# A graph network's first propagation layer: ten sums opened at once, and twelve products of zeros before them

### What is the reference?

```python
def _L0_gnn_ref(x, edge_index, W_in, b_in, W_out, b_out):
    row, col = (edge_index[0], edge_index[1])        # N = 3125 nodes, 50000 edges
    h = x @ W_in + b_in                              # 64 features
    deg = jax.ops.segment_sum(jnp.ones(row.shape[0], dtype=h.dtype), row, num_segments=N)
    deg_inv_sqrt = jnp.where(deg > 0, jax.lax.rsqrt(jnp.maximum(deg, 1.0)) * jnp.where(deg > 0, 1.0, 0.0), 0.0)
    edge_weight = deg_inv_sqrt[row] * deg_inv_sqrt[col]
    acc = h
    cur = h
    for _ in range(NUM_LAYERS):                      # 3
        msgs = cur[col] * edge_weight[:, None]
        cur = jax.ops.segment_sum(msgs, row, num_segments=N)
        acc = acc + cur
    final = acc / (NUM_LAYERS + 1)
    return final @ W_out + b_out
...
x = x + _L0_gnn_ref(relu(layernorm(x)), ...)
x = x + _L1_gnn_ref(relu(layernorm(x)), ...)         # 64 edge types, 16 bases
```

### What was edited?

In layer 1 (`layer == 0`), the ten sums of the first two blocks are all open at once: as each part of u arrives, TensorE adds its products to all ten, with `start=False`, onto the zeros that the counting stage left in banks 0 to 5; each sum has its 192 columns in half a bank of its own. The later blocks and layers are unchanged. Between the degrees and the first of these sums TensorE makes twelve products of zeros with 512 columns into bank 6.

```diff
@@ -66,6 +66,7 @@
 HALF = S // 2
 RING = 4
 IOTA_BANK = 7
+IDLE_MM = 12
 CRING = 6
 COEF_BANK = 6
 SIXTH, SIXTH_SHIFT = 10923, 16
@@ -1037,6 +1038,10 @@
                 last = add_degrees(k)
             last.then_inc(deg_done, 1)
 
+            pe.wait_ge(coef_cp, CT_TURNS)
+            for _ in range(IDLE_MM):
+                pe.matmul(ps[:, COEF_BANK, :], zb, zw, start=True, stop=True)
+
             def turn_acc(b):
 
                 pe.wait_ge(acc_done, b + 1)
@@ -1067,16 +1072,25 @@
                     if got >= 2:
                         pe.wait_ge(prop_read, got - 1)
 
-                    def sums(i, lo, hi):
+                    def sums(i, lo, hi, onto_zeros=False, b=b, got=got):
                         m = STARTS[b] + i
                         at = (got % 2) * 1536 + i * SLOT
                         for k in range(lo, hi):
                             ins = pe.matmul(psf[:, at:at + PART], CT[:, k, m * P:(m + 1) * P], u[:, k, :],
-                                            start=(k == 0), stop=(k == NG - 1))
+                                            start=(k == 0 and not onto_zeros), stop=(k == NG - 1),
+                                            skip_group_check=onto_zeros)
                         if hi == NG:
                             ins.then_inc(prop_done, 1)
 
-                    if b == 0:
+                    if layer == 0 and b == 0:
+                        for part in range(NB):
+                            pe.wait_ge(u_ready, part + 1)
+                            for early in range(2):
+                                for i in range(SIZES[early]):
+                                    sums(i, STARTS[part], STARTS[part + 1], True, early, early)
+                    elif layer == 0 and b == 1:
+                        pass
+                    elif b == 0:
                         for part in range(NB):
                             pe.wait_ge(u_ready, layer * NB + part + 1)
                             for i in range(0, SIZES[b], 2):
```

### Where does the old version spend its time?

One profiled execution on the slowest core, in us unless ns is written; L12 is line 12 of the kernel. 1 busy time (PEld: TensorE's weight loads), 2 busy tenths in 40 slices (PEclk: granted clock), 3 DMA queues, 4 the chain that ended last, 5 costly groups with the idle time before them and its releaser, 6 DMA issues.

```text
span 1008.6 us, 27165 instructions
## 1 busy us (share of the span) xinstructions
PE 805.6 (80%) x5567; PEld 581.8 (58%) x5571; DVE 737.5 (73%) x2438; ACT 357.0 (35%) x708; POOL 443.6 (44%) x532
## 2 busy tenths in 40 slices
PE   3667776767896999999449889988888889887876
PEld 2522232222454999999337667666666667555545
DVE  7979999999764554435437777777677778888884
ACT  0502457788883000002324454444343332222100
POOL 2013323223000000011177777777777777777772
PEclk9789989899875999999759999999999999999998
DMA  4012345566442000012682212221211122212122
GB/s 120 1 38 81 104 116 129 139 152 156 116 107 51 2 1 2 1 33 77 199 251 52 55 52 52 52 52 52 53 53 52 52 52 52 54 53 52 52 52 83
DMA packets 64847, 73.24 MB, mean 73 GB/s; under 512 B 12803, under 2 KB 53178, under 8 KB 64666
## 3 DMA queue, kind: packets, MB, share of 16 engines
q1 hardware_dynamic: 48362, 37.30, 13.7%
q0 software_dynamic: 16432, 35.29, 13.3%
HBM read 43.85 MB, written 8.22 MB: 52 GB/s over the span
## 4 chain that ended last, share of the span: by engine, by line
PE 37%; DVE 23%; issue 14%; DVEq 9%; POOL 8%; DMA 6%; SPq 2%; ACT 1%; POOLq 0%; ACTq 0%
PE ps L1074 14%; PE ps L1141 12%; POOL CT L564 8%; PE ps L999 5%; DMA CT<-h_dram,src_col 5%; DVE ohbuf L761 5%; DVE CT L880 4%; DVE CT L883 2%; DVE u L761 2%; DVEq L883 2%; PE ps L1121 2%; DVEq L123 2%; DVE coef_sum L732 2%; DVEq L880 1%; DVE ohbuf L756 1%
## 5 line engine op out<-in xcount | busy, mean ns | idle before, releaser
L564 POOL DMA_INDIRECT CT<-h_dram,src_col x391 | 369.8, 946 | 125.2 <-issue 97.2
L1141 PE MATMUL ps<-CT 128*128 128x256 f32 x1180 | 306.0, 408 | 64.2 <-DVE CT L880 32.9
L1141 PEld LDWEIGHTS ps<-CT 128*128 128x128 f32 x1180 | 205.9, 193 | 158.9 <-issue 140.3
L883 DVE SCALAR_TENSOR_TENSOR CT<-ps,dlP,CT 128x256 f32<-128x256 f32 x580 | 279.4, 482 | 4.5
L880 DVE COPY CT<-CT 128x128 f32 x590 | 146.9, 249 | 121.7 <-PE ps L1141 62.6
L1282 ACT COPY CT<-ps 128x256 f32<-128x256 f32 x200 | 77.8, 389 | 310.3 <-PE ps L1141 306.3
L999 PE MATMUL ps<-ohbuf 128*128 128x400 bf16 x395 | 119.1, 384 | 35.7 <-DVE ohbuf L761 14.1
L1221 ACT CAST stage<-ps 128x800 bf16<-128x800 f32 x100 | 82.4, 824 | 95.0 <-PE ps L999 94.6
L1074 PE MATMUL ps<-u,CT 128*128 128x192 bf16 x1250 | 108.0, 249 | 6.3 <-DVEq L811 6.3
L519 POOL DMA_DIRECT2D u<-types_dram x49 | 32.7, 672 | 181.1 <-PE ps L1007 167.1
L1074 PEld LDWEIGHTS ps<-u,CT 128*128 128x128 bf16 x1250 | 104.6, 99 | 8.6 <-DVEq L811 7.8
(11 more groups left out here) (173 smaller groups left out, 652.7 us busy)
## 6 DMA issues: line engine op xcount, KB each, us to landing
CT<-stage SPq DMA_DIRECT2D x200, 100.0 KB, 3.2
u<-types_dram POOLq DMA_DIRECT2D x49, 128.0 KB, 3.5
CT<-h_dram,src_col POOLq DMA_INDIRECT x391, 2.5
coef_dram<-coef_out POOLq DMA_DIRECT2D x49, 64.0 KB, 3.6
CT<-coef_dram SPq DMA_DIRECT2D x1, 3048.0 KB, 10.8
out<-CT SPq DMA_DIRECT2D x4, 256.0 KB
ohbuf<-x SPq DMA_DIRECT2D x3, 320.0 KB, 3.7
x_dram<-ohbuf SPq DMA_DIRECT2D x3, 320.0 KB, 2.4
```

The lines of the kernel that those rows point to most:

```text
L564: pool.indirect_dma_start(out=gring[:, (j + 1) % GRING, :], out_offset=None, in_=h2_dram, in_offset=bass.IndirectOffsetOnAxis(ap=src_col[: ...
L883: dve.scalar_tensor_tensor(kpair[:, u, :, :], nodes.unsqueeze(1).broadcast_to([P, BASES, WIN]), dl, coef_flat[:, ds(tiles * -BASES + NT * ...
L1141: pe.matmul(ps[:, ds(summed.place(counts[u][0], RING), 1), 0:WIN * BASES], gpair[:, u, :], kpair[:, u, :, :].rearrange("p b d -> p (b d)") ...
```

### How long did it take before?

| | |
|---|---|
| time, median of 3 runs | 1011.59 us |
| the profiled execution | 1010.13 us, span 1008.6 us |
| TensorE matmul / weight load busy | 805.6 us (80%) / 581.8 us |
| VectorE / ScalarE / GpSimd busy | 737.5 / 357.0 / 443.6 us |
| mean granted TensorE clock | 0.935 of full speed |
| matmuls of the propagation (L1074) with tile u | 1250, 108.0 us busy, mean 249 ns |

### What was expected?

VectorE's parts of u, then TensorE, were taken to bound the stretch; after the change TensorE alone, with 250 matmuls in 20.8 us. The third block starts 3.3 us earlier and all behind it follows: 1008.2 us, range 1006.0 to 1011.0.

### Did it help?

Change in run time: -0.4%.

The changed kernel takes 1008.13 us (median of 6 runs, 1006.64 to 1009.44), the kernel before beside it 1012.06 us: the ratio is 0.996, with a 95% interval of 0.995 to 0.997. That is 3.9 us less, where the forecast was 3.4 us less (1008.2 us, against a median before of 1011.59 us from three runs). Measured again in another session it was 1008.80 us against 1011.81 us, ratio 0.9972 (0.9962 to 0.9982).

A forecast was written before the change was run, and what follows sets the result against it.

The forecast's parts named there:

- VectorE's last part of u set the end before: First two blocks: TensorE waited for u until 331.39 us before; with the change its 250 matmuls, 20.8 us, set the end.
- The sum of the stretch: Degrees to third block: true matmuls start at 321.5 us, end at 342.3; third block at 343.1 instead of 346.45.
- the 0.44 to 0.46 scaled from 172 ns a matmul: Twelve 512-column products of zeros at the low clock: 0.44 to 0.46 us each, about 5.4 us together.
- one new wait: Third block's start: first block closes only 0.8 us ahead of the second, while VectorE's three reads take 1.6 us.
- The way to the other side: Zeros don't raise the clock: first 20 or so matmuls at 172 ns, gain about 1.4 us, possibly 1012.5 us; no separate chance.
- Everything behind it moves by the same amount: All stages behind the third block's start follow TensorE and shift by the same 3.3 us.

The follow-up runs named there:

- early zeros: Changed kernel with 8 products of zeros ahead of the last group of degree sums and 16 behind it in place of 12; 1007.65 us, 0.9952 of the kernel before.
- 8 and 16 zeros: Changed kernel with 8 products of zeros ahead of the last degrees, 16 behind, and the first block closed 30 matmuls ahead of the second; 1004.85 us.
- 8 and 9 zeros: Changed kernel with 8 products of zeros ahead of the last degrees, 9 behind, and the first block closed ahead of the second; 1006.91 us, 0.9951 of before.

### Why was the prediction right?

VectorE makes u, the nodes' scaled features, in six parts, and the first propagation layer multiplies them in blocks of five sums. The main cause: with the sums of the first two blocks open at once, TensorE works on their 250 matmuls while VectorE still makes u. From VectorE's first read of the degrees to the first matmul of the third block (D) it was 30.24 us before and 26.90 us after, in one profiled execution each, and the kernel became 3.9 us shorter (1012.06 to 1008.13 us; 3.0 us in a second session).

- VectorE's last part of u set the end before, TensorE's own work sets it after. This was forecast, and doses show it: with 12 more products of zeros in the changed kernel D grew by 2.58 us, and with 48 more by 9.5 us, while 12 and even 24 zeros in the kernel before left D at 30.2 us. The parts of u came every 1.6 to 2.7 us, and not every 2.1 to 2.7 as the forecast had it (the last at 331.39, 1.61 us behind the fifth in the trace of before), which changes nothing in the sum.
- The sum of the stretch held nearly to the tenth: the end of the 250 matmuls was forecast at 26.1 us behind the degrees' read and came at 26.03; the third block at 26.9 and came at 26.90. That is partly luck, for two small errors cancelled in it. The zeros took 0.427 us each (4.70 us for eleven, start to start) and not the 0.44 to 0.46 scaled from 172 ns a matmul. Those 172 ns were a row of 2.58 us shared out over 15, which counts the last one's way to its end; in the trace of before the weight loads of that row start 160 ns apart, and 160 ns by 512 columns for 192 is 0.427 us. So true work began 4.90 us behind the read and not 5.3; and the clock rose 5.6 us behind the read and not 5.3, so about four true matmuls ran at the low level first.
- The change makes one new wait: the third block needs the first block's banks, which VectorE must have read. It was forecast as about 0.8 us and was 0.87 us. It is VectorE's three reads of the first block: with the first block closed 30 matmuls ahead of the second in place of 10, the pause was gone.
- The way to the other side, that products of zeros don't raise the clock, is ruled out: with eight of them ahead of the last degrees the clock was at 1.00 at 316.0, with nothing but zeros and one-column matmuls since 311.7, where without zeros it stood at 0.50 until 325.4. So products of zeros can bring the clock up, in that trace 4.1 us behind their start. They don't always do so as soon: in the version that also closes the first block first, eight of them left the clock at 0.50 until 321.3, 7.9 us behind their start.
- What each half is worth was not forecast apart, and the runs give it: the sums without the zeros bring 2.13 of the 3.34 us of D (ratio of the time 0.9986, 0.9976 to 0.9995), the zeros without the sums nothing (D 30.2 us, medians 1.2 us above and, with 24 of them, 0.6 us below the kernel before). The zeros pay only on top of the sums: 1.21 us of D, from one profile each.
- Ten open sums are more than needed. With only the first block's five open, D was 26.48 us and the time 0.9967 (0.9955 to 0.9979) of before: as good, with no new wait. The kernel before ran three sums in that time, those that lie in a bank of their own; adding onto written zeros is how the changed kernels keep two sums of one bank open. No run here shows what two open sums of one bank do without the zeros.
- "Everything behind it moves by the same amount" holds for medians as far as they resolve it: 6.16 us more of D, with 60 zeros, gave 6.43 us more time (4.8 to 8.5). It doesn't hold for a single pair of profiles, whose spans differed by 0.7 us: from D's end to the first pair product of the second network thirteen profiles took 177.9 to 181.6 us, in a stretch that waits for loads that are in flight together (DMA engines busy for 1.01 and 1.02 of the time in the two profiles above), and the profile of before was the shortest.
- The total came within 0.1 us of the forecast, and that is luck: the forecast counted 3.4 us down from 1011.59 us, while the kernel before measured 1012.06 us beside the change. The change itself measured 3.9 and 3.0 us in two sessions, and several variants lie 1 to 2.6 us off what their D says (24 zeros with the ten sums: D 0.76 us less, median 2.4 us less). Whether that is scatter or something in the later stages that goes with each program stays open.

The lowest median belongs to the version that closes the first block ahead of the second and puts eight zeros in the idle time ahead of the last degrees, 16 behind: 1004.85 us, 0.9925 (0.9907 to 0.9942) of before. D was 25.70 us in its profile, 4.54 us less than before, so 2.6 of its 7.1 us are not accounted for.

### What carries over to other kernels?

When one engine hands its work over in parts and the next can use each part at once, give it just enough open sums to fill the time between parts (here five, which left a pause of 0.23 us); in this kernel accumulators that were zero already held ten sums in six banks. Raise TensorE's clock with products of zeros (here from 0.50 to 1.00 before the true work, with eight of them in idle time) only where the work behind them is TensorE's own path (here worth 1.2 us of D with the open sums, nothing without them), put them into idle time and let them end when the work arrives. To see an effect of 1 to 3 us in 1,000, measure the stretch itself from a landmark of the same execution and take the total from many runs; a single pair of profiles showed 0.7 us of 3.9.

### What did the hardware show that was not expected?

- From the start of the first dense work (products of zeros, or sums where there are none) to a granted clock of 1.00 the profiles took 5.4 us before (320.02 to 325.4), 5.8 after the change (315.66 to 321.46) and 5.7 in its second profile (317.50 to 323.2), 5.3 without zeros (322.05 to 327.4), 6.0 with five sums (315.53 to 321.5), 5.8 and 4.1 with the ten sums and 24 and 60 zeros (316.14 to 321.9, 317.01 to 321.1), 5.5 and 3.6 in the kernel before with 12 and with 24 zeros (315.76 to 321.3, 317.31 to 320.9), 3.4 with the first block closed first (317.47 to 320.8), 4.1 with early zeros (311.71 to 315.8), and with both 7.9 (8 and 16 zeros, 313.47 to 321.4) and 4.1 (8 and 9 zeros, 313.05 to 317.1). In the one with 7.9 us the eight zeros and the one-column matmuls behind them left the clock at 0.50, where in two others eight zeros had it up 4.1 us behind their start. What sets the time in each no run isolates. Without that one the times spread over 2.6 us (3.4 to 6.0), at half speed 1.3 us of work by estimate (2.6 halved): an uncertainty that a forecast for this kernel should carry where it hangs on the rise.
- A pause of 1.88 us directly behind nine fast products of zeros (2.10 us for the nine) left the clock at 1.00 (8 and 9 zeros, 320 to 323).
- GpSimd's gathers kept their pace in every profile (391 in 487.6 to 488.2 us) and so carried the whole shift of D to their last one, and yet the time from the last gather to the end varied by 5 us (16.8 to 21.9 us), more than that from the first pair product (482.2 to 484.6 us): the end goes with VectorE and TensorE behind them.
